# Graph attention layer: part of the node scores by TensorE, feature products inside the score chain, eight dense buffers

**Trace summary.** One profiled execution on the slowest core, in us unless ns is written; L12 is line 12 of the kernel. 1 busy time (PEld: TensorE's weight loads), 2 busy tenths in 40 slices (PEclk: granted clock), 3 DMA queues, 4 the chain that ended last, 5 costly groups with the idle time before them and its releaser, 6 DMA issues.

```text
span 1057.1 us, 8201 instructions
## 1 busy us (share of the span) xinstructions
PE 247.1 (23%) x1644; PEld 217.2 (21%) x1644; DVE 836.5 (79%) x2217; ACT 460.6 (44%) x1282; POOL 643.2 (61%) x657
## 2 busy tenths in 40 slices
PE   1031000000128866666666571000000000000000
PEld 0010000000027765666556570000000000000000
DVE  8979999999768999899899864049968787887830
ACT  1200200000006555454454542000687978897898
POOL 4678877776477777777774000677766675767100
PEclk9985555555559988888888855555555555555555
DMA  6634047773213333233332110248799888989813
GB/s 147 204 87 147 17 148 249 229 242 86 62 32 67 77 66 71 64 67 64 65 67 55 38 38 15 54 107 202 181 254 253 232 233 255 243 240 261 208 80 131
DMA packets 89657, 141.03 MB, mean 133 GB/s; under 512 B 64190, under 2 KB 65265, under 8 KB 87490
## 3 DMA queue, kind: packets, MB, share of 16 engines
q0 software_dynamic: 27472, 67.51, 27.7%
q1 hardware_dynamic: 60978, 69.99, 20.7%
q10 hardware_dynamic: 1156, 3.01, 0.9%
HBM read 97.64 MB, written 42.82 MB: 133 GB/s over the span
## 4 chain that ended last, share of the span: by engine, by line
DVE 51%; ACT 13%; PE 10%; POOL 10%; DMA 9%; issue 6%; DVEq 0%; ACTq 0%; POOLq 0%; SPq 0%
ACT xs L769 12%; POOL xs L555 8%; DVE yard L1047 6%; DVE yard L1211 6%; DVE arx L1050 5%; PE psA L838 5%; PE psG L849 3%; DVE prod L1317 3%; DMA out_dram<-xs 3%; DVE prod L1061 2%; DVE yard L1232 2%; DMA xs<-in_x_dram 2%; DVE elb L1064 2%; DVE st L1219 2%; DMA xs<-slot_rows,qidx 2%
## 5 line engine op out<-in xcount | busy, mean ns | idle before, releaser
L596 POOL DMA_INDIRECT xs<-in_x_dram,srcb x392 | 401.6, 1025 | 130.5 <-issue 128.3
L769 ACT ACTIVATE xs<-xs,arx 128x64 f32<-128x64 f32 (+1 forms) x784 | 261.3, 425 | 3.9 <-DVE arx L1332 3.9
L555 POOL DMA_INDIRECT xs<-slot_rows,qidx x196 | 187.8, 958 | 95.1 <-issue 56.6
L838 PE MATMUL psA<-yard,xs 128*65 128x128 f32 x784 | 122.4, 313 | 26.3 <-DVE yard L1211 25.3
L1317 DVE BATCH_NORM_STATS2 prod<-xs 128x6 f32<-128x64 f32 (+1 forms) x784 | 100.7, 208 | 13.2 <-DMA xs<-in_x_dram 13.2
L838 PEld LDWEIGHTS psA<-yard,xs 128*65 128x65 f32 x784 | 103.9, 160 | 35.4 <-DVE yard L1211 32.1
L849 PE MATMUL psG<-w,yard 65*128 65x129 f32 x784 | 109.0, 293 | 0.0
L1211 DVE TENSOR_SCALAR yard<-iota,lrb,wb 128x128 f32<-128x128 f32 x392 | 107.4, 360 | 0.5
L849 PEld LDWEIGHTS psG<-w,yard 65*128 65x128 f32 x784 | 103.0, 209 | 1.0
L1307 DVE COPY_PREDICATED xs<-psT,xs 128x1664 f32<-128x1664 int32 (+1 forms) x16 | 30.3, 1893 | 83.0 <-DMA xs<-slot_rows,qidx 83.0
L709 ACT COPY yard<-psA 65x384 f32<-65x384 f32 x132 | 60.9, 462 | 28.9 <-PE psG L849 21.4
(11 more groups left out here) (241 smaller groups left out, 578.3 us busy)
## 6 DMA issues: line engine op xcount, KB each, us to landing
yard<-in_x_dram SPq DMA_DIRECT2D x30, 832.0 KB, 4.4
xs<-in_x_dram POOLq DMA_DIRECT2D x30, 832.0 KB, 10.7
out_dram<-xs SPq DMA_DIRECT2D x15, 1664.0 KB, 6.4
slot_rows<-yard SPq DMA_DIRECT2D x64, 192.0 KB, 2.3
xs<-in_x_dram,srcb POOLq DMA_INDIRECT x392, 2.6
xs<-slot_rows,qidx POOLq DMA_INDIRECT x196, 4.1
home<-in_edge_attr_dram SPq DMA_DIRECT2D x1, 3072.0 KB
end_rows<-xs SPq DMA_DIRECT2D x2, 392.0 KB
```

Source lines behind the costliest of these rows:

```text
L555: gp.indirect_dma_start(to, None, table, bass.IndirectOffsetOnAxis(ap=numbers, axis=0)).then_inc(s, 16)
L596: gp.indirect_dma_start(xs[:, g % RING, 0:D], None, x[:, :], bass.IndirectOffsetOnAxis(ap=srcb[:, g:g + 1], axis=0)).then_inc(s_gs[c], 16)
L769: ins = A.activation(wt[i % WR][0:np_, j, :], wt[i % WR][0:np_, j, :], ACT.Identity, bias=fin[i % 2][0:np_, 2, j:j + 1], scale=fin[i % 2][ ...
L838: ins = T.matmul(psA[0:E1, u % 2, j * BK:(j + 1) * BK], xs[:, (k * EP + b0 + j) % RING, :], hotw[u % 4][:, j, :], start=True, stop=True)
```

**Timings so far.**

| | before |
|---|---|
| median of 3 timed runs | 1066.75 us (1064.04 to 1067.85) |
| profiled execution | 1058.87 us, span 1057.1 us |
| busy: VectorE, GpSimd, ScalarE | 836.5, 643.2, 460.6 us |
| busy: TensorE matmul, weight load | 247.1, 217.2 us |
| VectorE busy from 0 to 45, 45 to 120, 120 to 200 us | 39.57, 66.35, 78.62 us |
| 800 to 1000 us: VectorE, ScalarE, GpSimd busy | 164.92, 166.00, 125.48 us |
| 800 to 1000 us: DMA share, rate | 0.89, 239 GB/s |
| feature products: 16 multiplies (L1021), 16 sums (L1023) | 10.9, 11.0 us |
| a chunk of source scores in the block stage (L1061 x2, L1064) | 1.30 + 1.23 us |
| last node slot step; first multiply of the node scores behind it | 141.24; 141.85 us |
| GpSimd waiting for finished rows after its last gather | 87.2 us |
| granted TensorE clock, span in 40 slices | 9985555555559988888888855555555555555555 |

**Computes.**

```python
x_t = x @ W2.T
ar = (x * att_r).sum(-1)                                     # node scores
er = ar[dst]
f_srt = jnp.concatenate([x[src], edge_attr], axis=-1) @ W1.T
el = (f_srt * att_l).sum(-1)
e = leaky_relu(er + el, 0.01)
e_max = segment_max(e, dst, num_segments=N)
ex = jnp.exp(e - e_max[dst])
alpha = ex / segment_sum(ex, dst, num_segments=N)[dst]
h = segment_sum(x_t[src] * alpha[:, None], dst, num_segments=N)
out = layernorm(h + bias) * gamma + beta
return layernorm(x + out)
```

**Modification.** Of 780 columns of nodes (128 nodes each), the last 480 are now scored by TensorE: it transposes pairs of columns into PSUM, four to a bank, ScalarE copies the bank to SBUF, and TensorE multiplies each by a two-column matrix of `att_r`. These 60 groups are spread over the first stage, in the order of TensorE and ScalarE. VectorE keeps 12 tiles of 25 columns. The node loads of TensorE, the end masks and the transposed groups lie in ring rows from 46 and 117 on, so the gathers wait there. The edge features go through a DRAM copy, come back in two halves, and their products stand where the chain waits for memory, behind the node scores. Six chunks of source scores that stood there now stand in the block stage. The dense pass has eight tile buffers instead of five, and moments follow two tiles behind.

```diff
...
     QUADS = TW // 4 + 1
-    XN, XTILES = 26, 30
+    XN, XTILES = 25, 12
+    TX, TXTILES = 24, 20
+    XC0 = XN * XTILES
+    assert XC0 + TX * TXTILES == TW
+    X_ENDS, X_PAIR, X_CAT, X_LAST, X_NODE, X_MASK = 8, 3, 4, 2, 10, 2
+    TXC = TX // 8
+    NXC = TXC * TXTILES
...
         home = sb("home", [P, 10000])
-        attr = home[0:EP, 0:EW * DE].rearrange("p (e f) -> p e f", f=DE)
-        nmask = [home[:, b * (NW // 2):(b + 1) * (NW // 2)].bitcast(i16) for b in range(NBITS)]
-        NA = NBITS * (NW // 2)
-        nv, nu, nm0, nm1 = (home[:, NA + b * NW:NA + (b + 1) * NW] for b in range(4))
-        arn = nv
-        emask = [home[0:EP, EW * DE + b * (EW // 2):EW * DE + (b + 1) * (EW // 2)].bitcast(i16) for b in range(6)]
-        emask += [ends[0:EP, :, :].rearrange("p a b -> p (a b)")[:, b * (EW // 2):(b + 1) * (EW // 2)].bitcast(i16)
-                  for b in range(3)]
-        WR = 5
-        wt = [flat[:, b * TN * D:(b + 1) * TN * D].rearrange("p (n f) -> p n f", f=D) for b in range(WR)]
+        AW = EW // 2 * DE
+        nu, nm0, nm1 = (home[:, b * NW:(b + 1) * NW] for b in range(3))
+        nmask = [home[:, AW + b * (NW // 2):AW + (b + 1) * (NW // 2)].bitcast(i16) for b in range(NBITS)]
+        NA = AW + NBITS * (NW // 2)
+        nv = arn = home[:, NA:NA + NW]
+        assert 3 * NW <= AW
+        WR, WX, WS = 8, 5, 4
+        wt = [(flat if b < WX else home)[:, b % WX * TN * D:(b % WX + 1) * TN * D].rearrange("p (n f) -> p n f", f=D)
+              for b in range(WR)]
...
                for b in range(2)]
+        attr = [a[0:EP, 0:AW].rearrange("p (e f) -> p e f", f=DE) for a in (home, yard)]
         prod = sb("prod", [P, 18, D])
+        emask = [a[0:EP, o + b * (EW // 2):o + (b + 1) * (EW // 2)].bitcast(i16) for a, o, n in (
+            (home, NA + NW, 2), (ends[:, :, :].rearrange("p a b -> p (a b)"), 0, 3),
+            (prod[:, :, :].rearrange("p n f -> p (n f)"), 0, 4)) for b in range(n)]
+        EMS, XPS = 46, 117
+        em32 = [flat[0:EP, EMS * E1 + b * EW:EMS * E1 + (b + 1) * EW].bitcast(i32) for b in range(EBITS)]
+        xp = [flat[:, XPS * E1 + b * TX * D:XPS * E1 + (b + 1) * TX * D] for b in range(3)]
+        XT = XPS * E1 + 3 * TX * D
+        xt2 = [flat[:, XT + b * 512:XT + (b + 1) * 512] for b in range(2)]
+        assert EMS * E1 + EBITS * EW <= XPS * E1 and XT + 1024 <= ZONE * E1
...
                 sp.dma_start(rows[:, k, :], row.unsqueeze(0).broadcast_to([P, D])).then_inc(s_load, 16)
-            sp.wait_ge(s_apad, 1)
-            edges(attr, edge_attr, s_attr)
+            for h in range(2):
+                with nc.allow_non_contiguous_dma(reason="one number for each partition"):
+                    sp.dma_start(att2[h * D:(h + 1) * D, h:h + 1], att_r.unsqueeze(1)).then_inc(s_att, 16)
+            sp.dma_start(attr_rows[0:EDGES, :].rearrange("(p n) f -> p (n f)", p=125),
+                         edge_attr.rearrange("(p n) f -> p (n f)", p=125)).then_inc(s_attr, 16)
...
                          ).then_inc(s_zero, 16)
+            sp.dma_start(attr_rows[EDGES:EP * EW, :].rearrange("(p n) f -> p (n f)", p=2),
+                         pairwin[0:2, 0:(EP * EW - EDGES) // 2 * DE]).then_inc(s_zero, 16)
...
+            sp.wait_ge(s_attr, 16)
+            sp.wait_ge(s_zero, 16 * 12)
+            for h, (s, n) in enumerate(((s_nsw, 16), (s_arx, 1))):
+                sp.wait_ge(s, n)
+                if h:
+                    sp.wait_ge(s_half, 16)
+                sp.dma_start(attr[h], attr_rows.rearrange("(p e) f -> p e f", p=EP)[:, h * (EW // 2):(h + 1) * (EW // 2), :]
+                             ).then_inc(s_half, 16)
...
                 sp.wait_ge(s_y, i + 1)
-                sp.dma_start(tile_rows(out, i), part(wt[i % WR], i)).then_inc(s_st[i % WR], 16)
-            for b in range(WR):
-                sp.wait_ge(s_st[b], 16 * len(range(b, TILES + 1, WR)))
+                if i >= WS:
+                    sp.wait_ge(s_st[i % WS], 16 * (i // WS))
+                sp.dma_start(tile_rows(out, i), part(wt[i % WR], i)).then_inc(s_st[i % WS], 16)
+            for b in range(WS):
+                sp.wait_ge(s_st[b], 16 * len(range(b, TILES + 1, WS)))
...
-            AT = {26: end_windows, 42: rank_rows, 50: node_windows, 56: halo_windows, 164: ar_windows, 174: edge_windows}
+            AT = {32: end_windows, 50: rank_rows, 57: node_windows, 64: halo_windows, 121: ar_windows, 133: edge_windows}
...
                         AT[g]()
+                    if g == EMS:
+                        pool.wait_ge(s_ends, 1)
+                        pool.wait_ge(s_emc, EBITS)
+                    if g == XPS:
+                        pool.wait_ge(s_xm, NXC)
...
                     gp.indirect_dma_start(xs[:, g % RING, 0:D], None, x[:, :], bass.IndirectOffsetOnAxis(
-                        ap=srcb[:, g:g + 1], axis=0)).then_inc(s_gs[c], 16)
+                        ap=srcb[:, g:g + 1], axis=0)).then_inc(s_gs[c % GS], 16)
...
                 if i >= WR:
-                    pool.wait_ge(s_st[i % WR], 16 * (i // WR))
+                    pool.wait_ge(s_st[(i - WR) % WS], 16 * ((i - WR) // WS + 1))
...
             act.wait_ge(s_lrt, 1)
-            A.copy(lrb[:, :], psA[:, 0, 0:NB]).then_inc(s_lrb, 1)
+            A.copy(lrb[:, :], psT[:, 1, 0:NB]).then_inc(s_lrb, 1)
+            next_xc = [0]
+            def transposed(n):
+                for k in range(next_xc[0], next_xc[0] + n):
+                    act.wait_ge(s_xtp, k + 1)
+                    if k >= 2:
+                        act.wait_ge(s_xm, k - 1)
+                    A.copy(xt2[k % 2], psA[:, k % 2, :]).then_inc(s_xt, 1)
+                    if k % TXC == TXC - 1 and k // TXC + 3 < TXTILES:
+                        x_for_tensor(act, k // TXC + 3)
+                next_xc[0] += n
...
                 act.wait_ge(s_em, b + 1)
-                A.copy(emask[b], (m0, m1)[b % 2][:, 0:EW].bitcast(i32)).then_inc(s_emc, 1)
+                A.copy(emask[b], em32[b]).then_inc(s_emc, 1)
+                if b >= EBITS - X_ENDS:
+                    transposed(1)
...
             A.copy(pairs[:, :, 0], u_[:, 0:EW].bitcast(i32)).then_inc(s_pairc, 1)
+            transposed(X_PAIR)
...
+            transposed(X_CAT)
...
+            transposed(X_NODE)
...
                 A.copy(nmask[b], (nm0, nm1)[i % 2].bitcast(i32)).then_inc(s_nmc, 1)
+                transposed(X_MASK)
...
+            transposed(NXC - next_xc[0])
+            act.wait_ge(s_xm, NXC)
+            A.copy(arx[:, XC0:TW], psG[0][:, 1, 0:TX * TXTILES]).then_inc(s_arp, 1)
+            act.wait_ge(s_arp, 1)
...
             act.wait_ge(s_arw, 32)
-            act.wait_ge(s_zero, 16 * 11)
+            act.wait_ge(s_zero, 16 * 12)
...
             act.wait_ge(s_arm, 1)
-            act.dma_start(ar_rows.rearrange("(p n) w -> p (n w)", p=P)[:, EW:EW + NW], nu).then_inc(s_arrow, 16)
+            act.dma_start(ar_rows.rearrange("(p n) w -> p (n w)", p=P)[:, EW:EW + NW], arn).then_inc(s_arrow, 16)
...
             pe.wait_ge(s_cum, 1)
-            T.matmul(psA[0:EP, 1, 0:1], tri[:, :], cum[:, EW - 1:EW], start=True, stop=True).then_inc(s_rps, 1)
+            T.matmul(psT[0:EP, 0, 1:2], tri[:, :], cum[:, EW - 1:EW], start=True, stop=True).then_inc(s_rps, 1)
             pe.wait_ge(s_lr, 1)
+            pe.wait_ge(s_srcb, 1)
             for k in range(KB):
-                ins = T.transpose(psA[:, 0, k * EP:(k + 1) * EP], lrp[:, k * BK:(k + 1) * BK], ident[0:EP, 0:EP])
+                ins = T.transpose(psT[:, 1, k * EP:(k + 1) * EP], lrp[:, k * BK:(k + 1) * BK], ident[0:EP, 0:EP])
...
+            next_xc = [0]
+            def node_products(k):
+                pe.wait_ge(s_xt, k + 1)
+                for j in range(4):
+                    c = k * 8 + 2 * j
+                    ins = T.matmul(psG[0][:, 1, c:c + 2], xt2[k % 2][:, j * P:(j + 1) * P], att2[:, :], start=True, stop=True)
+                ins.then_inc(s_xm, 1)
+            def transposes(n):
+                for k in range(next_xc[0], next_xc[0] + n):
+                    t = k // TXC
+                    if k % TXC == 0:
+                        pe.wait_ge(s_xp[t % 3], 16 * (t // 3 + 1))
+                    if k >= 2:
+                        pe.wait_ge(s_xt, k - 1)
+                    for j in range(4):
+                        a = (k % TXC * 4 + j) * P
+                        ins = T.transpose(psA[:, k % 2, j * P:(j + 1) * P], xp[t % 3][:, a:a + P], ident[:, :])
+                    ins.then_inc(s_xtp, 1)
+                    if k:
+                        node_products(k - 1)
+                next_xc[0] += n
+            pe.wait_ge(s_att, 32)
+            transposes(X_ENDS + X_PAIR)
...
             T.matmul(psG[0][:, 0, 0:D + DE], alrep[:, :], w1[:, :], start=True, stop=True)
-            T.matmul(psG[0][0:D, 1, 0:D], w2[:, :], centre[:, :], start=True, stop=True).then_inc(s_wps, 1)
+            T.matmul(psG[0][0:D, 0, BK:BK + D], w2[:, :], centre[:, :], start=True, stop=True).then_inc(s_wps, 1)
```

(130 more changed lines are left out.)

**Predicted.** VectorE, 92% busy from 0 to 200 us on one chain, was taken to bound the kernel until the first block sums. The terms -57 + 14 - 20 = -63 us, a little back for late gathers, gave 1005 us, range 965 to 1038.

**After the run.** The edit saved 5.1% of the run time.

The changed kernel takes 1011.57 us (median of four runs, 1009.7 to 1012.74) against 1065.39 us before; the ratio is 0.9489, interval 0.9442 to 0.9536. The profiled execution took 1009.7 us and has a span of 1008.0 us.

A forecast was written before the change was run, and what follows sets the result against it.

The forecast's parts named there:

- VectorE bounds the first stage, and its node scores are on the chain: Until the first block sums: VectorE 92% busy on one chain; node scores fall from 120.3 to 46 us, 74 us leave.
- TensorE ends its columns at about 190 us, and the score chain ends near 248 instead of 305 us: First stage: 60 groups end between 155 and 215 us, 190 taken; node-score rows leave at about 211 instead of 273.7 us.
- the price of a group: TensorE's four transposes and four small products: 3.5 us at the slow clock, half at the fast, 105 to 210 us in all.
- The feature products move into waits at the same price: First stage: the products of the edge features move into waits but still cost 22 us.
- The source scores that filled those waits come back as about 15 us in the block stage: Six chunks of source scores, about 15 us, move from first-stage waits to the block stage; the sum counts +14 us.
- The gathers have 87 us to spare at their end: Gathers are held up at two new waits, but had 87 us to spare at their end; only a little is lost.
- Eight buffers are worth 20 us: Dense pass: eight buffers remove GpSimd's 33.3 us of waits for stores; with DMA engines 89% busy, 20 us counted.
- The way to a slower kernel: First stage: TensorE stays slow, ScalarE's copies delay VectorE's ten mask steps, DMA gives nothing back: 1080 us; chance of slower 0.04.

**Why the prediction was right.**

The prediction gave 1005 us with a range of 965 to 1038, and 1011.57 us were measured, 54 us less than before. The main cause is the one it named: the 480 columns of node scores that left VectorE's chain. With all 780 columns on VectorE again and the rest of the change kept, the kernel took 1059.82 us, 48.3 us more, and the score chain ended 48.8 us later. Point by point:

- **VectorE bounds the first stage, and its node scores are on the chain.** Right. They fell from 120.3 to 46.1 us. VectorE finished its own columns at 171.4 us, with 172 forecast.
- **TensorE ends its columns at about 190 us, and the score chain ends near 248 instead of 305 us.** Right in size, in part by luck: the last product ended at 193 us, the score chain's last scan at 245.3 us. The prediction counted 25 of the 60 groups before 95 us, which is what the trace shows, and put the end of the other 35 at 155 to 215 us, by clock; 190 was chosen between. The granted clock stayed at 0.50 from 95 to 193 us, for which its price gives 215. But the price of a group was wrong at both ends, 3.5 us at the slow and half of that at the fast clock: groups came every 2.45 us at the slow clock and, where they were fast, every 1.26 us. Of the 2.45 us the four transposes took 0.88 us until the first product started, with one instruction each, where the prediction had 1.76 us. It had read that price as one of the slow clock; the granted clock reads 1.00 in that stretch of the kernel before (60.61 to 67.65 us), though the pace, 0.88 us for an instruction of 512 columns, is close to that at 0.50 (0.71 us for 392 columns in the changed kernel). That TensorE and not VectorE ended the node scores is shown by moving 48 columns back to VectorE: TensorE was through 13.6 us earlier and the kernel took 1001.34 us.
- **The feature products move into waits at the same price.** Half right. Their 22 us left the stretch ahead of the node slots, but VectorE's first step of the slots came only 2 us earlier (97.75 instead of 99.72 us): three more node tiles stand there, and it waited 9.7 us for a row window. With all columns on VectorE again and the rest of the change kept, the score chain ended 11.0 us earlier than before, half of the 22 us.
- **The source scores that filled those waits come back as about 15 us in the block stage.** Right in the work, mis-sized in the stage: the sum had 14 us, and the block stage grew by 23.2 us. VectorE's busy time in it grew by 16.0 us (290.8 to 306.8), its wait for ScalarE's squares by 6.0 us (19.8 to 25.8; why is not shown), its wait for gathers by 1.1 us. Putting the chunks back into the wait of the first stage took those 16 us of work out again (291.1), but bought nothing on the clock (1009.31 us, the same ratio 0.9489), because VectorE then waited 16.1 us for gathers.
- **The gathers have 87 us to spare at their end.** This step failed, though it cost the forecast only the 1.1 us just named. Those 87.2 us run from the last gather to the finished rows, over the blocks that still use the gathered rows, so they are no slack. The block stage ended 34 to 36 us behind the last gather in every variant of the changed kernel that was measured, and 66.9 us behind it before (636.4 less 569.5): by this the room was about 32 us, and a first stage shortened by 60 us used it up. The last gather came only 5.6 us earlier than before, since GpSimd's 392 gathers with their gaps alone take over 500 us (396.5 us busy and 124.8 us between them). With the chunks back and twelve gathers drawn into GpSimd's 15.4 us wait, the kernel took 995.54 us: to gain more, both limits had to move. Gathers moved alone were not run; the 1.1 us that VectorE waited for them is about what that could give.
- **Eight buffers are worth 20 us.** Right for the buffers, while the longer lag that came with them was put at nothing. With five buffers and moments one tile behind, as before the change, the kernel took 1022.72 us; with eight buffers at that same lag 1000.39 us, 22.3 us less; the changed kernel, with moments two tiles behind, 1011.57 us. The wait for stores vanished (33.3 us before, none after), and the stretch from ScalarE's first column work to the end fell from 309.3 to 279.1 us. But moments two tiles behind start that work one tile later, 88 us behind the first row window (the fetch of a tile's rows) instead of 70. What was missed is that a longer pipeline has to be filled once. The Trainium skill says (Perfetto Trace Analysis, section Optimization Strategy) that the same gap repeating on the engine that should be saturated can mean too few buffers for the next tile. The trace agrees for GpSimd, though it was not the busiest engine there (before the change it was busy for 125.48 us from 800 to 1000 us, ScalarE for 166.00): nine waits for stores of up to 5.9 us before, none after.
- **The way to a slower kernel: ScalarE, copying two groups between node masks, holds up VectorE's mask steps.** It does, by 7.8 us (0.44, 1.13 and 6.22 us before the last steps). VectorE was through with its columns at 171.4 us all the same, before TensorE, and TensorE's end set the chain.

The sum gave -63 us. The traces show -49.1 us: 9 us were missed in the block stage and 8 us in the dense pass, and the first stage gained 3 us beyond the forecast. The timed medians fell by 54 us, since the profiled run of before (1058.87 us) lies below its timed ones.

**What to carry to other kernels.**

When a chain is shortened by some 60 us, ask for each engine beside it when it could finish at the earliest, and don't take an engine's idle time at its end for slack before you know what the consumer does in that time: here the gathers became the second limit, and freeing VectorE alone bought nothing until they moved too. Work given to another engine is best divided where both end together; the trace shows who waits for whom at the join (17.6 us here, of which about 6 us are the trip through memory). More buffers pay in the steady part, and a longer lag costs a fill at the start: here eight buffers gave 22 us and the second tile of lag took 8 to 11 us back, so change the two one at a time.

**What the runs showed of the hardware that was not expected.**

The pace of TensorE's groups didn't follow the granted clock as the profile gives it. Stretches of the changed kernel (stretch, its length, TensorE's busy us and instructions, granted clock, DMA share, GB/s):

```profile
28.00:50.00 22.00, 22.00 (x109) 1.00 0.95 352
69.00:75.00 6.00, 5.50 (x49) 1.00 0.84 252
108.00:145.00 37.00, 37.00 (x184) 0.50 0.37 111
```

TensorE's timeline in the changed kernel (start us, us, instructions):

```profile
42.63 1.09 PE L896 MATMUL psA<-ident,xs 128*128 128x128 f32 x4
...
45.08 1.09 PE L896 MATMUL psA<-ident,xs 128*128 128x128 f32 x4
...
63.39 6.10 PE L915 MATMUL psG<-xs,hot 98*98 98x512 f32 x8
69.32 0.60 PE L896 MATMUL psA<-ident,xs 128*128 128x128 f32 x4
...
70.58 0.63 PE L896 MATMUL psA<-ident,xs 128*128 128x128 f32 x4
...
114.59 1.09 PE L896 MATMUL psA<-ident,xs 128*128 128x128 f32 x4
```

From 28 to 50 us the row gives 1.00, the 2.4 GHz level, and a group came every 2.45 us (42.63 to 45.08); from 108 to 145 us it gives 0.50, the 1.2 GHz level, and the pace was the same 2.45 us. Right behind eight matmul instructions of 512 columns (63.39 to 69.5 us) groups came every 1.26 us (69.32 to 70.58), and from 75.7 us on every 2.45 us again, at 0.50, with no idle time of TensorE between the two paces. From 108 to 145 us TensorE was busy for all of the 37 us, and the clock did not rise. So a granted clock of 1.00 early in this program goes with either pace, and no run here explains it.

The Trainium skill says (TensorE: Matmul & The Clock Gate, section Part 4: PE-mode transpose) that the fast clock doesn't engage for transposes. The trace doesn't settle that: the 37 us at 0.50 hold products between the transposes, and behind the eight dense instructions four transposes took 0.60 us, at the fast pace, instead of 1.09.
